# A transformer block in one program: own PSUM banks for the tiles of head and tail, ten more warm-up passes, and another order of the tail's value, turned and output products

## The chip, the cores and the metric

The kernel runs on one core of a Trainium2 chip. The metric is the device time of one execution in microseconds (us), as the median over several executions; less is better. Engine names are those of the profile: PE is TensorE (PEld its weight loads), DVE VectorE, ACT ScalarE, POOL GpSimd, SP the engine that issues the DMAs.

## The reference

Sixteen sequences of 512 tokens with 128 channels pass through half a feed-forward block with spiking neurons, causal attention with 16 heads and ALiBi slopes, and the same half feed-forward block again:

```python
def _L0_ffn_ref(x, W_fc, W_proj):
    h = jnp.square(jax.nn.relu(jnp.einsum('bsd,fd->bsf', x, W_fc)))
    y = jnp.einsum('bsf,df->bsd', h, W_proj)
    def step(mem, _):
        reset = jax.lax.stop_gradient(spike_fn(mem - THRESHOLD))
        mem_new = BETA * mem + y - reset * THRESHOLD
        spk = spike_fn(mem_new - THRESHOLD)
        return (mem_new, spk)
    _, spks = jax.lax.scan(step, mem0, None, length=NUM_STEPS)   # NUM_STEPS = 5
    return jnp.sum(spks, axis=0) / NUM_STEPS
...
x = x + 0.5 * _L0_ffn_ref(_layernorm(x, axis=-1), L0_ffn_W_fc, L0_ffn_W_proj)
x = x + _L0_attn_ref(_layernorm(x, axis=-1), L0_attn_w_qkv, L0_attn_w_out, L0_attn_b_out)
x = x + 0.5 * _L0_ffn_ref(_layernorm(x, axis=-1), L0_ffn_W_fc, L0_ffn_W_proj)
```

## The kernel before, in words

Every engine runs its own program, written out by hand, and the engines meet at semaphores. The work is a software pipeline: batch `b` has eight slots, one for each pair of heads, and each slot has six beats (`BEATS`). `run` gives every engine the same frame: `head()`, eight slots of batch 0, a loop over batches 1 to 14, eight slots of batch 15, `tail()`. In a slot PE makes the score tiles of its pair, turns (transposes) the normalised probabilities of the pair before (`turn`, five turns `T` of four 128x128 transposes, into two `turn_bank`s), multiplies the turned probabilities of the pair before that with the values (`pv`, into `pv_bank`), and does the "side" tiles of the table `SIDE`: projections `q`, `k`, `v`, the transposed layer norms `t1`, `t2`, `t3`, the feed-forward tiles `fc1`/`fc3` (four each) and `y1`/`y3` (two each), and the output projection `out`. ACT takes the exponentials, copies turned tiles to SBUF (`turned_out`) and the value product (`att_out`, once a pair), and reads the side tiles (`high_half`: copy or relu). DVE adds the bias, takes row maxima, reciprocals, squares the relu in head and tail, and does the 13 spiking steps. POOL normalises the probabilities.

PSUM has eight banks: three for scores, two for turned tiles, one spare, one for the value product (`pv_bank`), two for side tiles (`side_bank`). Side tile number `n` of the table goes to `side_bank[n % 2]` wherever it is made, in head and tail too. So a tile waits until the reader of the last tile with the same parity is done (`freed`, `last_user`, and `users` in `chain`).

The head is the first feed-forward block of batch 0, a chain with nothing beside it: `t1`, four `fc1`, two `y1`, the spiking steps in two halves (`block_by_halves`), layer norm, `t2`, then four products `FIRST` (query and key projections of the first two heads, three 128x512 matmuls each, line 374, 375 and 378, reading `queries`), then the first scores. `keep_warm(n)` puts n dummy matmuls on PE (line 512; one fp32 matmul is two passes in the trace, so n reads as x2n there). The last thing before the first slot is a `keep_warm(5)`.

The tail is what is left of batch 15: in slot 7 pair 7 has its scores, pair 6 its turned tiles, pair 5 its value product. `tail()` on PE runs an empty slot `B, 0`, in which the five turns of pair 7 and the value product of pair 6 stand at their beats, with `early(k)` after each beat: `last_out(k, range(6))`, the share of pairs 0 to 5 in output tile k (six 128x128 matmuls, line 483). Slot `B, 1` has the value product of pair 7. Then PE waits for `s_att` and adds the shares of pairs 6 and 7 to all four output tiles; DVE adds the residual to each, layer norm follows, `keep_warm(16)` covers it, and the last feed-forward block runs as a chain: `t3`, `keep_warm(5)`, four `fc3`, two `y3`, spiking steps by halves, and two stores.

A turn waits for the POOL norm of the tiles it needs (`s_norm`) and for the copy of the turn two before it (`s_turned_out`); `pv` waits for the copies of all turned tiles of its pair and for the copy of the previous pair's product (`s_att`).

Of the kernel before, what the change touches and what calls it, by code (L numbers as in the profile page):

```python
# [5 lines left out]
ALU = mybir.AluOpType  # L6
# [4 lines left out]
P = 128  # L11
# [69 lines left out]
def macaron_kernel(nc: bass.Bass, x, w_qkv, w_out, b_out, w_fc, w_proj, out):  # L81
    ctx = ExitStack()
    with ctx:
# [108 lines left out]
        def pair_no(b, p):  # L192
            return b * PAIRS + (p + 1)
# [177 lines left out]
        def _(pe):  # L371
# [115 lines left out]

            def side(n, kind, i, off, b, s, par, last):

                if last:  # L490
                    wait(pe, *last)
                dst = side_bank[n % 2][:, :]
                b, par = b + off, (par + off) % 2
                if kind in "qk":
                    qk_tile(dst, kind, b, (s + 1) % PAIRS, par)
                elif kind == "v":
                    v_tile(dst, s // 2, i, par)
                elif kind in ("t1", "t2", "t3"):
                    norm_turn(dst, int(kind[1]), b)
                elif kind in ("fc1", "fc3"):  # L500
                    fc_tile(dst, int(kind[2]), i, b)
                elif kind in ("y1", "y3"):
                    y_tile(dst, int(kind[1]), i, b)
                else:
                    out_tile(dst, i, b, par)

            first_bank = side_bank + turn_bank

# [23 lines left out]

            def chain(b, names, users=None):

                tiles = [(n, s, kind, i) for n, (s, _, kind, i, off) in enumerate(SIDE) if kind in names]
                users = dict(users or {})
                for n, s, kind, i in tiles:
                    side(n, kind, i, 0, b, s, b % 2, users.get(n % 2))
                    users[n % 2] = freed(kind, i, b, s)
                return users  # L540

            def head():

# [11 lines left out]
                users = chain(0, ("fc1",), {n % 2: freed("t1", 0, 0, 0) for n, x in enumerate(SIDE) if x[2] == "t1"})  # L555
                pe.wait_ge(s_wproj_out, 1)
                users = chain(0, ("y1",), users)
                pe.wait_ge(s_x1, 1)
                keep_warm(9)
                users = chain(0, ("t2",), users)  # L560
                pe.wait_ge(s_xhi[2], 1)
                for m, (h, kind) in enumerate(FIRST):
                    if m < 2:
                        pe.wait_ge(s_wtwice, m + 3)
                        pe.wait_ge(*users[m])
                    product3(first_bank[m][:, :], *[twice_view[:, c:c + P] for c in (weights_twice(kind, low, h) for low in range(2))], xa_hi[:, 0, :], xa_lo[:, 0, :],
                             (s_xlo[2], 1) if m == 0 else None).then_inc(s_dup, 1)
                pe.wait_ge(s_wvlo, 1)
                pe.wait_ge(s_wo, 32)
                keep_warm(5)  # L570

            def tail():

                b, par = B - 1, (B - 1) % 2

                def early(k):
                    if k == 0:
                        pe.wait_ge(s_att, pair_no(b, PAIRS - 3))
                        wait(pe, s_biased, tile_no(b, PAIRS - 1, BEATS - 1))
# [12 lines left out]
                keep_warm(5)  # L592
                chain(b, ("fc3", "y3"), users)

# [4 lines left out]
        def _(dve):  # L599
# [82 lines left out]
            def block_by_halves(dst, src, w, b, done):  # L682

                lead = 5
# [5 lines left out]
                for half in range(2):  # L690
                    tiles = slice(half * NT // 2, (half + 1) * NT // 2)
                    dve.wait_ge(s_spk_half[half], spike_ops * (1 if w == 1 else 2))
                    dve.scalar_tensor_tensor(
                        out=dst[:, tiles, :], in0=spikes[:, half * N // 2:(half + 1) * N // 2].rearrange("p (t c) -> p t c", c=C),
                        scalar=0.5 / STEPS, in1=src[:, tiles, :], op0=ALU.mult,
                        op1=ALU.add).then_inc(s_block_half if half == 0 else done, 1)

# [22 lines left out]

            def low_half(n, kind, i, b, s, par):

                src = side_bank[n % 2][:, :]
                if kind == "q":
# [71 lines left out]
            def head():  # L796
# [6 lines left out]
                normalise(1, x_in[:, 0, :, :], 0)  # L803
                low_half(number("t1"), "t1", 0, 0, 0, 0)

# [20 lines left out]
                weights_low(1, wk_hi, wk_lo)  # L826
                low_half(number("t2"), "t2", 0, 0, 0, 0)
                for m, (h, kind) in enumerate(FIRST):
                    dve.wait_ge(s_dup_hi, m + 1)
                    bank = (side_bank + turn_bank)[m]  # L830
                    if kind == "q":
                        ins = dve.tensor_tensor(q_lo[:, 0, h, :], bank[:, :], q_hi[:, 0, h, :].bitcast(F32), ALU.subtract)
                    else:
                        ins = dve.tensor_tensor(keys[DH:P, 0, h, :], bank[DH:P, :], keys[DH:P, 0, h, :].bitcast(F32), ALU.subtract)
                    ins.then_inc(s_first[h], 1)
                dve.wait_ge(s_alibi, 1)

            def tail():
                for s in range(2):
                    slot(B, s, B % 2, ())  # L840
                b = B - 1
                for t in range(NT):
# [8 lines left out]
                normalise(3, x2, b)  # L851
                low_half(number("t3"), "t3", 0, b, 0, b % 2)
                for i in range(FC):
# [9 lines left out]
        def _(act):  # L863
# [29 lines left out]

            def high_half(n, kind, i, b, s, par):

                src = side_bank[n % 2][:, :]
                if kind in "qk":
# [55 lines left out]
            def chain(b, names):  # L953
                for n, (s, _, kind, i, off) in enumerate(SIDE):
                    if kind in names:
                        high_half(n, kind, i, b, s, b % 2)

            def head():
# [27 lines left out]
                for m, (h, kind) in enumerate(FIRST):  # L986
                    act.wait_ge(s_dup, m + 1)
                    if kind == "q":
                        ins = act.copy(q_hi[:, 0, h, :], (side_bank + turn_bank)[m][:, :])
                    else:  # L990
                        ins = act.copy(keys[:, 0, h, :], (side_bank + turn_bank)[m][:, :])
                    ins.then_inc(s_dup_hi, 1)
# [3 lines left out]
            def tail():  # L996
                for s in range(2):
                    slot(B, s, B % 2, ())
                chain(B - 1, ("t3", "fc3", "y3"))

# [4 lines left out]
        def _(pool):  # L1005
# [57 lines left out]
            def tail():  # L1063
                for s in range(2):
                    slot(B, s, B % 2, ())
                inverse_std(3, B - 1)
# [28 lines left out]
```

## Time and profile before

| what | value |
| --- | --- |
| time, median of 3 runs (lowest to highest) | 1653.11 us (1652.53 to 1654.51) |
| time of the profiled execution | 1654.96 us |
| its span, first to last instruction | 1653.2 us |
| PE busy in the span | 96% |
| DVE, ACT, POOL busy | 71%, 78%, 57% |
| mean granted TensorE clock | 0.989 |

The profiled execution took 1.8 us more than its span and 1.85 us more than the median. Busy shares are means over the whole program; head (until about 41 us) and tail (from about 1610 us) have other limits than the loop. The granted clock is a share of 2.4 GHz; it has two levels here, 1.00 and 0.50.

### The profile page before, as it was taken

The page shows a single profiled execution, that of the slowest core. Times are in us where ns is not written, and L with a number is a line of the kernel's source. Part 1 is how long each engine was busy: PE and PEld are TensorE (multiplying, and loading weights), DVE is VectorE, ACT ScalarE, POOL GpSimd, SP SyncE. Part 2 cuts the span into 40 slices and gives each one's busy share as a digit, 9 for nine tenths or more (in the row PEclk, how much of TensorE's full clock was granted, in tenths as well). Part 3 has the DMA queues.
Part 4 walks back from the last instruction along what each step waited for, and adds up shares of the span by engine and source line. Part 5 has one row for each costly group of instructions (what it writes and reads, how often), then busy time and mean ns, then how long its engine had stood idle before and what let it go on. Part 6 is the DMA issues. An engine that isn't in the chain of part 4 may idle for free.

```text
span 1653.2 us, 34904 instructions
## 1 busy us (share of the span) xinstructions
PE 1584.1 (96%) x10922; PEld 1295.4 (78%) x10922; DVE 1180.7 (71%) x4264; ACT 1294.3 (78%) x3468; POOL 947.8 (57%) x1252
## 2 busy tenths in 40 slices
PE   6899999999999999999999999999999999999996
PEld 5777878788787887878788787887878788787775
DVE  5575785858769586785848769586785858778564
ACT  5688887878878787887878878788887878878782
POOL 2555565656656566565656656566565656656460
PEclk7999999999999999999999999999999999999998
DMA  2454544444545444544444545444544444545430
GB/s 85 86 116 93 114 102 96 100 106 93 122 87 117 90 95 100 116 104 94 102 101 95 122 87 112 91 99 100 116 104 93 104 102 96 113 88 114 96 84 14
DMA packets 80054, 163.17 MB, mean 99 GB/s; under 512 B 12800, under 2 KB 30848, under 8 KB 79744
## 3 DMA queue, kind: packets, MB, share of 16 engines
q1 hardware_dynamic: 79872, 160.94, 44.9%
q8 instruction: 90, 1.47, 0.4%
q14 instruction: 92, 0.75, 0.1%
HBM read 6.88 MB, written 4.19 MB: 7 GB/s over the span
## 4 chain that ended last, share of the span: by engine, by line
PE 78%; DVE 11%; DMA 4%; issue 4%; ACT 1%; SPq 1%; POOL 0%; DVEq 0%; POOLq 0%; ACTq 0%
PE bank L423 13%; PE bank L408 13%; PE bank L394 8%; PE bank L395 8%; PE bank L374 7%; PE bank L468 7%; PE bank L476 6%; PE bank L375 6%; PE bank L378 6%; DMA queries<-queries 4%; DVE negsc L610 2%; DVE drive L670 2%; DVE spikes L667 1%; DVE queries L727 1%; DVE negmem L673 1%
## 5 line engine op out<-in xcount | busy, mean ns | idle before, releaser
L1012 POOL TENSOR_TENSOR prob<-prob,rsum 128x512 f32<-128x512 f32 (+3 forms) x1024 | 761.7, 760 | 633.9 <-DVE rsum L619 632.9
L874 ACT ACTIVATE prob<-negsc,negmax 128x512 f32<-128x512 f32 (+3 forms) x1024 | 575.6, 565 | 108.7 <-DVE negmax L610 103.4
L610 DVE CUSTOM_DVE_ANT_0 negsc<-bank,alibi 128x512 f32<-128x512 f32 (+3 forms) x1024 | 466.4, 474 | 1.0 <-PE bank L395 0.6
L885 ACT COPY probT<-bank 128x512 f32<-128x512 f32 x640 | 362.0, 587 | 63.5 <-PE bank L408 63.5
L394 PE MATMUL bank<-keys,queries 128*128 128x256 f32 (+2 forms) x1024 | 346.7, 350 | 31.3 <-issue 26.1
L619 DVE RECIPROCAL rsum<-sums 128x1 f32<-128x1 f32 (+1 forms) x768 | 121.4, 158 | 353.1 <-PE bank L395 335.7
L408 PE MATMUL bank<-ident,prob 128*128 128x128 f32 x2560 | 364.4, 273 | 1.3 <-POOL prob L1012 1.3
L408 PEld LDWEIGHTS bank<-ident,prob 128*128 128x128 f32 x2560 | 301.0, 140 | 26.1 <-POOL prob L1012 4.8
L395 PE MATMUL bank<-keys,queries 128*128 128x256 f32 (+2 forms) x1024 | 318.6, 325 | 0.0
L423 PE MATMUL bank<-probT,vals 128*64 128x512 f32 (+3 forms) x2048 | 303.9, 439 | 0.7 <-ACT probT L885 0.7
L423 PEld LDWEIGHTS bank<-probT,vals 128*64 128x64 f32 x2048 | 135.5, 136 | 159.7 <-issue 135.4
L394 PEld LDWEIGHTS bank<-keys,queries 128*128 128x128 f32 x1024 | 194.0, 189 | 58.0 <-issue 35.9
L395 PEld LDWEIGHTS bank<-keys,queries 128*128 128x128 f32 x1024 | 194.7, 190 | 13.1
L874 ACT ACTIVATION_READ_ACCUMULATOR prob<-negsc,negmax 128x1 f32 x1024 | 199.0, 194 | 0.0
L892 ACT COPY attT<-bank 128x512 f32<-128x512 f32 x128 | 75.1, 587 | 92.3 <-PE bank L423 92.2
L1018 POOL TENSOR_TENSOR hid<-hid 128x512 f32<-128x512 f32 x120 | 129.9, 1093 | 4.0 <-ACT hid L927 3.8
L468 PE MATMUL bank<-wproj,hid 128*128 128x128 f32 x1024 | 127.5, 278 | 0.7 <-ACT hid L927 0.7
L468 PEld LDWEIGHTS bank<-wproj,hid 128*128 128x128 f32 x1024 | 119.1, 192 | 6.8 <-issue 3.0
L476 PE MATMUL bank<-wo,attT 128*128 128x128 f32 x960 | 117.0, 275 | 0.0
L476 PEld LDWEIGHTS bank<-wo,attT 128*128 128x128 f32 x960 | 113.0, 192 | 1.4 <-issue 0.2
L667 DVE SCALAR_TENSOR_TENSOR spikes<-negmem,spikes 128x512 f32<-128x512 f32 (+1 forms) x136 | 113.1, 834 | 1.2
L734 DVE TENSOR_TENSOR k_lo<-bank,keys 128x512 fp32r<-128x512 f32 x127 | 86.5, 681 | 18.5 <-ACT keys L902 17.8
(102 smaller groups left out, 2221.8 us busy)
## 6 DMA issues: line engine op xcount, KB each, us to landing
queries<-queries SPq DMA_DIRECT2D x381, 256.0 KB, 2.9
keys<-k_lo SPq DMA_DIRECT2D x254, 128.0 KB, 2.7
keys<-keys SPq DMA_DIRECT2D x127, 128.0 KB, 2.3
x_in<-in_L_attn_x_dram SPq DMA_DIRECT2D x16, 256.0 KB, 3.1
out_dram<-x SPq DMA_DIRECT2D x15, 256.0 KB, 2.4
prob<-in_L_attn_w_qkv_dram SPq DMA_DIRECT2D x1, 1536.0 KB, 9.3
wo<-in_L_attn_w_out_dram SPq DMA_DIRECT2D x1, 512.0 KB, 10.3
probT<-in_L_ffn_W_fc_dram SPq DMA_DIRECT2D x1, 256.0 KB, 3.4
```

Of the source, the lines that this page charges most:

```text
L394: pe.matmul(dst, q_hi[:, p % 2, h, rows], keys[:, p % 2, h, 0:width], start=True, stop=False)
L395: mm = pe.matmul(dst, q_lo[:, p % 2, h, rows], keys[:, p % 2, h, 0:width], start=False, stop=True)
L408: mm = pe.transpose(turn_bank[n % 2][:, col:col + P], prob[:, p % 2, h, PCOL[i] + j * P:PCOL[i] + (j + 1) * P], ident[:, :])
L423: mm = pe.matmul(pv_bank[h * DH:(h + 1) * DH, j * P:N], vals[:, (p // 2) % 2, j, (p % 2) * P + h * DH:(p % 2) * P + (h + 1) * DH], probT[: ...
L468: mm = pe.matmul(dst[:, t * C:(t + 1) * C], hid[:, i, rows], wproj[:, i, :], start=(i == 0 and t == 0), stop=(i == FC - 1), skip_group_che ...
L476: mm = pe.matmul(dst[:, 0:C], attT[:, att_at(m, par), t * P:(t + 1) * P], wo[:, m, :], start=(m == 0), stop=(m == PAIRS - 1))
L610: ins = dve.tensor_tensor_reduce(negsc[:, k % 3, col:col + WIDTH[i]], src, alibi[:, 2 * p + h, N - WIDTH[i]:N], 1.0, MASKED, ALU.add, ALU.min,
L667: ins = dve.scalar_tensor_tensor(out=spikes[:, cols], in0=mem[:, cols], scalar=sign * THRESHOLD, in1=spikes[:, cols], op0=fires, op1=ALU.add)
L874: ins = act.activation(prob[:, p % 2, h, PCOL[i]:PCOL[i] + WIDTH[i]], negsc[:, k % 3, col:col + WIDTH[i]], ACT.Exp, bias=negmax[:, p % 2, ...
L885: act.copy(probT[:, turn_slot(p, t), :], turn_bank[(len(TRUNS) * p + t) % 2][:, :]).then_inc(s_turned_out, 1)
L1012: ins = pool.tensor_tensor(pr, pr, rsum[:, p % 2, seg:seg + 1].to_broadcast([P, WIDTH[i]]), ALU.mult)
L1018: pool.tensor_tensor(hid[:, i, :], hid[:, i, :], hid[:, i, :], ALU.mult).then_inc(s_hid[w], 1)
```

## The change

It touches the head and the tail only. In them each tile of the chains gets a bank of its own: `end_bank` gives the transposes `score_bank[2]`, the four `fc` tiles the two turn and the two side banks, the two `y` tiles `score_bank[0]` and `[1]`; `FIRST` uses turn banks, then side banks. The waits for the former readers (`users`) are gone. In the head a `keep_warm(5)` comes in between `t2` and `FIRST`. In the tail PE's order is written out: the value product of pair 6 first, then turns and early outputs in alternation, the value product of pair 7, the shares of pair 6 in all outputs, the wait for `s_att`, the shares of pair 7. ACT's order in the tail follows. `block_by_halves` issues the first half's final operation between steps 9 and 10 of the second half. The core of the diff:

```diff
+        first_bank = turn_bank + side_bank
+
+        def end_bank(kind, i):
+
+            if kind[0] == "t":
+                return score_bank[2]
+            return (turn_bank + side_bank)[i] if kind[:2] == "fc" else score_bank[i]
...
-            def chain(b, names, users=None):
-
-                tiles = [(n, s, kind, i) for n, (s, _, kind, i, off) in enumerate(SIDE) if kind in names]
-                users = dict(users or {})
-                for n, s, kind, i in tiles:
-                    side(n, kind, i, 0, b, s, b % 2, users.get(n % 2))
-                    users[n % 2] = freed(kind, i, b, s)
-                return users
+            def chain(b, names):
+
+                for n, (s, _, kind, i, off) in enumerate(SIDE):
+                    if kind in names:
+                        side(n, kind, i, 0, b, s, b % 2, None, end_bank(kind, i))
...
                 keep_warm(9)
-                users = chain(0, ("t2",), users)
+                chain(0, ("t2",))
+                keep_warm(5)
                 pe.wait_ge(s_xhi[2], 1)
                 for m, (h, kind) in enumerate(FIRST):
                     if m < 2:
                         pe.wait_ge(s_wtwice, m + 3)
-                        pe.wait_ge(*users[m])
...
-                def early(k):
-                    if k == 0:
-                        pe.wait_ge(s_att, pair_no(b, PAIRS - 3))
-                        wait(pe, s_biased, tile_no(b, PAIRS - 1, BEATS - 1))
-                        for n in range(2):
-                            wait(pe, *last_user(len(SIDE) - (len(SIDE) - n) % 2, b, (-1, 0)))
-                    if k < NT:
-                        last_out(k, range(PAIRS - 2), par)
-
-                slot(B, 0, B % 2, (), early)
-                slot(B, 1, B % 2, ())
-                pe.wait_ge(s_att, pair_no(b, PAIRS - 1))
+                six, seven = (b, PAIRS - 2), (b, PAIRS - 1)
+                for j in PVORDER:
+                    pv(*six, j)
+                turn(*seven, 0)
+                wait(pe, s_biased, tile_no(*seven, BEATS - 1))
+                for n in range(2):
+                    wait(pe, *last_user(len(SIDE) - (len(SIDE) - n) % 2, b, (-1, 0)))
+                last_out(0, range(PAIRS - 2), par)
+                turn(*seven, 1)
+                last_out(1, range(PAIRS - 2), par)
+                turn(*seven, 2)
+                turn(*seven, 3)
+                last_out(2, range(PAIRS - 2), par)
+                turn(*seven, 4)
+                last_out(3, range(PAIRS - 2), par)
+                for j in PVORDER:
+                    pv(*seven, j)
                 for t in range(NT):
-                    last_out(t, range(PAIRS - 2, PAIRS), par)
+                    last_out(t, (PAIRS - 2,), par)
+                pe.wait_ge(s_att, pair_no(*seven))
+                for t in range(NT):
+                    last_out(t, (PAIRS - 1,), par)
                 keep_warm(16)
-                users = chain(b, ("t3",), {n: (s_x2, b * NT + NT) for n in range(2)})
+                chain(b, ("t3",))
                 keep_warm(5)
-                chain(b, ("fc3", "y3"), users)
+                chain(b, ("fc3", "y3"))
...
+                def finish(half):
+                    tiles = slice(half * NT // 2, (half + 1) * NT // 2)
+                    dve.wait_ge(s_spk_half[half], spike_ops * (1 if w == 1 else 2))
+                    dve.scalar_tensor_tensor(
...
                     if n >= lead:
                         spike_step(w, b, n - lead, 1)
...
+                    if n == spike_ops + 1:
+                        finish(0)
+                finish(1)
...
             def tail():
-                for s in range(2):
-                    slot(B, s, B % 2, ())
-                chain(B - 1, ("t3", "fc3", "y3"))
+                b = B - 1
+                turned_out(b, PAIRS - 1, 0)
+                att_out(b, PAIRS - 2, b % 2)
+                for t in range(1, len(TRUNS)):
+                    turned_out(b, PAIRS - 1, t)
+                att_out(b, PAIRS - 1, b % 2)
+                chain(b, ("t3", "fc3", "y3"))
```

How PE's instructions stand in the tail, before the change, from the last turns of pair 6 (the `x8`) to the shares of pairs 6 and 7 in the outputs (line 408 is a turn, 483 an output product, 423 the value product; its four rows repeat for pair 7):

```order
5133 L408 MATMUL bank<-ident,prob 128x128 x8
5134 L483 MATMUL bank<-wo,attT 128x128 x6
5135 L408 MATMUL bank<-ident,prob 128x128 x4
5136 L483 MATMUL bank<-wo,attT 128x128 x6
5137 L408 MATMUL bank<-ident,prob 128x128 x4
5138 L483 MATMUL bank<-wo,attT 128x128 x12
5139 L408 MATMUL bank<-ident,prob 128x128 x4
5140 L423 MATMUL bank<-probT,vals 64x512 x2
...
5144 L408 MATMUL bank<-ident,prob 128x128 x8
5145 L423 MATMUL bank<-probT,vals 64x512 x2
...
5149 L483 MATMUL bank<-wo,attT 128x128 x8
```

And with the change, from the same last turns of pair 6 on (lines 415, 490 and 430 are the turn, the output product and the value product there):

```order
5134 L415 MATMUL bank<-ident,prob 128x128 x8
5135 L430 MATMUL bank<-probT,vals 64x512 x2
...
5139 L415 MATMUL bank<-ident,prob 128x128 x4
5140 L490 MATMUL bank<-wo,attT 128x128 x6
5141 L415 MATMUL bank<-ident,prob 128x128 x4
5142 L490 MATMUL bank<-wo,attT 128x128 x6
5143 L415 MATMUL bank<-ident,prob 128x128 x8
5144 L490 MATMUL bank<-wo,attT 128x128 x6
5145 L415 MATMUL bank<-ident,prob 128x128 x4
5146 L490 MATMUL bank<-wo,attT 128x128 x6
5147 L430 MATMUL bank<-probT,vals 64x512 x2
...
5151 L490 MATMUL bank<-wo,attT 128x128 x8
```

The value product of pair 6 has moved from behind the third turn of pair 7 to the front, and four early outputs of six matmuls stand between the turns instead of ahead of them.

PE in the head with the change, from the `y1` tiles to the first product of `FIRST` (line 475 is `y`, 517 the dummy matmul, 458 the transposes of `t2`):

```order
18 L475 MATMUL bank<-wproj,hid 128x128 x16
19 L517 MATMUL bank<-ident 128x128 x9
20 L458 MATMUL bank<-ident,xn 128x128 x4
21 L517 MATMUL bank<-ident 128x128 x5
22 L381 MATMUL bank<-xa_hi,queries 128x512
```

Before the change the row with `x5` is not there, and the first product follows the transposes.

## Rows read from the trace of the kernel before

**Rows 1.** Windows of the head, PE: start and end, PE busy (matmuls), granted clock, DMA share

```profile
34.67:40.13 5.46, 5.46 (x13) 0.50 0.00 0
...
50.80:54.10 3.30, 3.30 (x11) 0.50 0.37 79
```

**Rows 2.** Timeline of PE in the head: start, us, instruction, idle before it and releaser

```profile
13.04 0.50 PE L374 MATMUL bank<-xf_hi,wfc_hi 128*128 128x512 f32 x1
...
27.40 4.21 PE L512 MATMUL bank<-ident 128*128 128x128 f32 x18 [8.79 <-DVE x L693]
32.09 1.09 PE L451 MATMUL bank<-ident,xn 128*128 128x128 f32 x4 [0.49 <-DVE xn L643]
34.67 0.77 PE L374 MATMUL bank<-xa_hi,queries 128*128 128x512 f32 x1 [1.49 <-DVE xa_lo L739]
...
39.93 1.52 PE L512 MATMUL bank<-ident 128*128 128x128 f32 x10
```

**Rows 3.** Timeline of ACT and of DVE in the head, at the first `y1` tile

```profile
16.86 0.37 ACT L936 COPY ysb<-bank 128x256 f32<-128x256 f32 x1 [1.53 <-PE bank L468]
...
14.67 1.38 DVE L808 TENSOR_TENSOR hid<-hid 128x512 f32<-128x512 f32 x2 [0.27 <-ACT hid L927]
```

**Rows 4.** Timeline of PE, three matmul groups of the tail

```profile
1608.74 1.03 PE L408 MATMUL bank<-ident,prob 128*128 128x128 f32 x8
...
1622.19 2.38 PE L423 MATMUL bank<-probT,vals 128*64 128x512 f32 x16 [0.73 <-ACT probT L885]
1625.25 2.05 PE L483 MATMUL bank<-wo,attT 128*128 128x128 f32 x16 [0.68 <-ACT attT L892]
```

**Rows 5.** The chain that ended last, tail: start, us on the chain, what

```profile
1615.03 2.68 PE bank L483 x24
1617.70 0.44 PE bank L408 x4
1618.14 2.30 PE bank L423 x16
...
1635.98 0.23 PE bank L375
```

**Rows 6.** Timeline of ACT and of DVE in the tail, attention part

```profile
1610.89 1.04 ACT L885 COPY probT<-bank 128x512 f32<-128x512 f32 x2
...
1626.00 0.29 DVE L711 TENSOR_TENSOR x<-bank,x1b 128x128 f32<-128x128 f32 x1 [12.89 <-PE bank L483]
1626.45 0.29 DVE L711 TENSOR_TENSOR x<-bank,x1b 128x128 f32<-128x128 f32 x1 [0.16 <-PE bank L483]
```

**Rows 7.** Timeline of PE, ACT and DVE in the last feed-forward block

```profile
1638.09 3.84 PE L468 MATMUL bank<-wproj,hid 128*128 128x128 f32 x32 [0.69 <-ACT hid L927]
...
1634.14 0.60 ACT L927 ACTIVATE hid<-bank 128x512 f32<-128x512 f32 x1 [1.79 <-PE bank L378]
...
1640.18 0.37 ACT L936 COPY ysb<-bank 128x256 f32<-128x256 f32 x1 [2.14 <-PE bank L468]
...
1638.07 0.69 DVE L855 TENSOR_TENSOR hid<-hid 128x512 f32<-128x512 f32 x1 [0.27 <-ACT hid L927]
```

**Rows 8.** Timeline of PE: idle times between 60 and 1600 us, three of 16

```profile
63.94 0.50 PE L394 MATMUL bank<-keys,queries 128*128 128x512 f32 x1 [2.18 <-DMA queries<-queries]
...
825.66 0.77 PE L394 MATMUL bank<-keys,queries 128*128 128x512 f32 x1 [2.29 <-issue]
...
1420.14 0.47 PE L394 MATMUL bank<-keys,queries 128*128 128x512 f32 x1 [1.83 <-issue]
```

**Rows 9.** Timeline of DVE and of SP's queue at the end

```profile
1648.38 0.43 DVE L667 SCALAR_TENSOR_TENSOR spikes<-negmem,spikes 128x256 f32<-128x256 f32 x1
1648.72 0.42 DVE L670 SCALAR_TENSOR_TENSOR drive<-negmem,ysb 128x256 f32<-128x256 f32 x1
1649.18 0.42 DVE L673 SCALAR_TENSOR_TENSOR negmem<-negmem,drive 128x256 f32<-128x256 f32 x1
...
1650.42 0.89 SPq L366 DMA_DIRECT2D out_dram<-x  x2
```

More of the change, by code:

```diff
@@ L486, in last_out, with side @@
                     mm.then_inc(s_out, 1)
-            def side(n, kind, i, off, b, s, par, last):
+            def side(n, kind, i, off, b, s, par, last, bank=None):
                 if last:
                     wait(pe, *last)
-                dst = side_bank[n % 2][:, :]
+                dst = (bank or side_bank[n % 2])[:, :]
                 b, par = b + off, (par + off) % 2
@@ L554, in head @@
                 pe.wait_ge(s_wfc_lo, 1)
-                users = chain(0, ("fc1",), {n % 2: freed("t1", 0, 0, 0) for n, x in enumerate(SIDE) if x[2] == "t1"})
+                chain(0, ("fc1",))
                 pe.wait_ge(s_wproj_out, 1)
-                users = chain(0, ("y1",), users)
+                chain(0, ("y1",))
                 pe.wait_ge(s_x1, 1)
                 keep_warm(9)
-                users = chain(0, ("t2",), users)
+                chain(0, ("t2",))
+                keep_warm(5)
                 pe.wait_ge(s_xhi[2], 1)
@@ L564, in head @@
                         pe.wait_ge(s_wtwice, m + 3)
-                        pe.wait_ge(*users[m])
-                    product3(first_bank[m][:, :], *[twice_view[:, c:c + P] for c in (weights_twice(kind, low, h) for low in range(2))], xa_hi[:, 0, :], xa_lo[:, 0, :],
+                    weights = [twice_view[:, c:c + P] for c in (weights_twice(kind, low, h) for low in range(2))]
+                    product3(first_bank[m][:, :], *weights, xa_hi[:, 0, :], xa_lo[:, 0, :],
                              (s_xlo[2], 1) if m == 0 else None).then_inc(s_dup, 1)
@@ L682, in block_by_halves @@
             def block_by_halves(dst, src, w, b, done):
+                def finish(half):
+                    tiles = slice(half * NT // 2, (half + 1) * NT // 2)
+                    dve.wait_ge(s_spk_half[half], spike_ops * (1 if w == 1 else 2))
+                    dve.scalar_tensor_tensor(
+                        out=dst[:, tiles, :], in0=spikes[:, half * N // 2:(half + 1) * N // 2].rearrange("p (t c) -> p t c", c=C),
+                        scalar=0.5 / STEPS, in1=src[:, tiles, :], op0=ALU.mult,
+                        op1=ALU.add).then_inc(s_block_half if half == 0 else done, 1)
                 lead = 5
@@ L689, in block_by_halves @@
                         spike_step(w, b, n - lead, 1)
[L690 to L696, printed above, removed]
+                    if n == spike_ops + 1:
+                        finish(0)
+                finish(1)
             def finish1(b, par):
@@ L719, in finish3, with low_half @@
                 add_spikes(x3[:, :, :], x2[:, :, :], 3, b, s_x3)
-            def low_half(n, kind, i, b, s, par):
-                src = side_bank[n % 2][:, :]
+            def low_half(n, kind, i, b, s, par, bank=None):
+                src = (bank or side_bank[n % 2])[:, :]
                 if kind == "q":
@@ L826, in head @@
                 weights_low(1, wk_hi, wk_lo)
-                low_half(number("t2"), "t2", 0, 0, 0, 0)
+                low_half(number("t2"), "t2", 0, 0, 0, 0, end_bank("t2", 0))
                 for m, (h, kind) in enumerate(FIRST):
                     dve.wait_ge(s_dup_hi, m + 1)
-                    bank = (side_bank + turn_bank)[m]
+                    bank = first_bank[m]
                     if kind == "q":
@@ L838, in tail @@
             def tail():
-                for s in range(2):
-                    slot(B, s, B % 2, ())
                 b = B - 1
+                for k in range(BEATS - 2, BEATS):
+                    recip(b, PAIRS - 1, k)
                 for t in range(NT):
@@ L892, in att_out, with high_half @@
                 act.copy(attT[:, att_at(p, par), :], pv_bank[:, :]).then_inc(s_att, 1)
-            def high_half(n, kind, i, b, s, par):
-                src = side_bank[n % 2][:, :]
+            def high_half(n, kind, i, b, s, par, bank=None):
+                src = (bank or side_bank[n % 2])[:, :]
                 if kind in "qk":
@@ L988, in head @@
                     if kind == "q":
-                        ins = act.copy(q_hi[:, 0, h, :], (side_bank + turn_bank)[m][:, :])
+                        ins = act.copy(q_hi[:, 0, h, :], first_bank[m][:, :])
                     else:
-                        ins = act.copy(keys[:, 0, h, :], (side_bank + turn_bank)[m][:, :])
+                        ins = act.copy(keys[:, 0, h, :], first_bank[m][:, :])
                     ins.then_inc(s_dup_hi, 1)
@@ L1063, in tail @@
             def tail():
-                for s in range(2):
-                    slot(B, s, B % 2, ())
+                for k in range(BEATS - 2, BEATS):
+                    norm(B - 1, PAIRS - 1, k)
                 inverse_std(3, B - 1)
```

9 lines of the change are left out of this document (3 added, 6 removed).

## The prediction, as it went on record

> **What bounds the kernel now.** I read the page first, then the granted clock by windows, the timeline of PE at both ends, and the chain that ended last. The loop, 96% of the program, is PE's: from 60 to 1600 us PE sits idle for over a microsecond in 16 places only, two of them in [rows 8]. The change doesn't touch it, so what the head and the tail gain or lose goes straight to the end. There PE waits in turn for ACT, DVE and POOL, and each wait has to be priced by itself. I change the time of the profiled execution, 1654.96 us (span 1653.2), by a sum of terms and take the same sum from the median, 1653.11; the 1.85 us between them stay on both sides. A difference within 0.2% (3.3 us) is about what a measurement of this kernel can't tell from no change, and the whole sum here is of that size.
>
> **The change part by part.**
>
> *Head, `fc1` and `y1` in banks of their own.* The third `fc1` tile starts at 13.04 behind a wait for the relu; its first matmul takes 0.50 where one in the stream takes 0.23 on the chain [rows 2, 5]: 0.26 less. The four relus then come a PE tile apart (3 x 0.23 = 0.69), the squares behind them take 1.38 for two [rows 3], also 0.69 each, so nothing piles up. The last square now ends at 14.67 + 1.38 = 16.05 and `ysb` is read at 16.86 [rows 3]; both move by 0.26. Against that stands `finish(0)` between steps 9 and 10: at the end the last step and `finish(1)` then follow each other and depend on each other. DVE's independent neighbours start 0.34 apart (1648.38, 1648.72), dependent ones 0.46 (1648.72, 1649.18) [rows 9]: about 0.1 more. The work is the same. Net gain 0.15; bounds 0 and 0.3.
>
> The Trainium skill (VectorE: DVE Perf Modes, "The DRAIN you can't avoid") says that each operation is followed by a flush of the pipeline whether or not a semaphore stands between. By that the 0.1 would be 0 and the head's term 0.26. The trace disagrees with that reading, by its 0.34 against 0.46, and I go by the trace.
>
> *Head, `keep_warm(5)` behind `t2`.* The clock is low after PE's idle 8.79 us: 18 dummy passes take 4.21 [rows 2], twice the 0.112 of a pass at full speed. It still is in all of `FIRST`: 34.67 to 40.13 at 0.50 [rows 1]. `FIRST` is twelve 128x512 matmuls, 5.46 us: 0.34 of start and 0.427 each. Ten dummy passes at this clock take 10 x 4.21/18 = 2.3 us [rows 2]. `t2` starts at 32.09 - 0.15 = 31.94 and takes 1.1, the dummies end at 35.3: `FIRST` starts 0.65 later than at 34.67, for which it waited for DVE's `xa_lo`. In exchange PE has no idle time from 31.94 on. What does that give? In the trace the clock rose after 3.3 us of work without a gap from 50.80 on [rows 1], and after 5.8 us from 34.67 on (between 40 and 41 us, the dummies after `FIRST`, ten in 1.52, being mostly at full speed [rows 2]). So it rises between 35.2 and 37.7. I take 36.9, nearer the longer value, since this stretch too comes after a long one at 0.50. Then three matmuls run at 0.427 (to 36.9) and nine at 0.23 (2.1), the dummies after them at 0.112 a pass (2.68/24 [rows 5]) take 1.1: first scores at 40.1 in place of 39.93 + 1.52 = 41.45. Gain 1.35 with the 0.15 in it, 1.2 by itself. Bounds: a rise at 35.2 gives 2.0, at 37.7 0.8, no rise before `FIRST` ends loses the 0.65. What stands behind `FIRST` follows: ACT's copy (0.6) and DVE's difference (0.7) of each product keep within the 0.69 to 1.28 of a product, and the first scores need only the first two.
>
> *Tail, order.* PE ends the turns of pair 6 at 1608.74 + 1.03 = 1609.77 [rows 4]. Value product 6 needs their copies, which ACT makes at 1610.89 for 1.04 [rows 6], after exponentials that stay where they are. So it starts at about 1611.98, and PE is idle for 2.2 us. From there at the chain's prices [rows 5] (value product 2.30, turn 0.44, six output matmuls 24 to 2.68, so 1.34): product 6 with 0.1 of start to 1614.38; turn 0 to 14.82; output 0 to 16.16; turn 1 to 16.60; output 1 to 17.94; turns 2 and 3 to 18.82; output 2 to 20.16; turn 4 to 20.60; output 3 to 21.94; product 7 to 24.24. No turn waits: POOL's last norms were what held turn 1 until 1614.37, and each copied turn has 1.3 us or more of output work to be made in. Then the shares of pair 6, eight passes, 0.90, to 25.14. Under them ACT copies product 7 (0.6, to 24.9), so the wait for `s_att`, 0.68 before, is covered; uncovered it would cost 0.6 here. The first output tile is done two passes later, 25.36, and DVE reads it 0.2 later, 1625.6 against 1626.00 [rows 6]. DVE's four residuals came 0.45 apart because PE's four passes did [rows 4, 6]; with two passes each they come at DVE's own pace, with the statistics between them, about 0.2 less in all. Gain 0.6. Bounds: 0.2 (0.1 lost at each of four changes of operation) and 0.8. Behind the new wait for the copy stand turn 0 and output 0, and nobody waits for these.
>
> *Tail, `fc3` and `y3` in banks of their own.* This is the largest term. Before, relu 0 starts at 1634.14, but the first `y3` tile at 1638.09, idle 0.69 for ACT's `hid`, because its bank is that of `fc3` tile 3; the last square, from 1638.07 to 1638.76, isn't what it waits for. `ysb` is read at 1640.18 [rows 7]. With four banks the relus start 0.69 apart: 1634.14, 34.83, 35.52, 36.21, the last done at 36.81; its square done at 37.52. `y3` has done its first three quarters by then. From the last square to the reading of `ysb` the same code takes 16.86 - 16.05 = 0.81 in the head [rows 3]. So 1638.33 in place of 1640.18: gain 1.85. Bounds 1.5 and 2.0.
>
> *Tail, last steps and stores.* `finish(1)` is 0.1 later, by [rows 9]. SP issues two stores in 0.89 from 1650.42; the second issue was behind the first, at about 1650.87. Now the first is issued a microsecond earlier and the second goes at 1650.85 (relative to the old schedule). Nothing either way; bounds -0.1 and +0.3 (the second store's data no longer behind the first's).
>
> Sum: 0.15 + 1.2 + 0.6 + 1.85 + 0 = 3.8. Profiled execution 1651.2, median 1649.3.
>
> **The rivals.**
>
> *The clock falls in the tail.* PE's new idle time of 2.2 us stands against 0.67 before it there. Idle 2.18 (at 63.94) and 2.29 (at 825.66) were each followed by the clock at 0.50 for 3.4 us; thirteen between 1.37 and 1.83, the longest at 1420.14, were not [rows 8]. At 0.50 matmul work takes double, so 3.4 us cost 1.7: gain 2.1, median 1651.0. For it: two out of two. Against it: two is few, and 2.2 is a forecast on an edge. If PE's last turn ends later by 0.3 it is gone. The Trainium skill (TensorE: Matmul & The Clock Gate, "Why this matters for your kernels") warns of idle gaps between bursts of matmuls for this reason; the trace agrees with its 2.18 and 2.29.
>
> *The dummies come too late.* 4.2 us of dummies from 27.40 on did not raise the clock [rows 2]. If neither do those behind `t2`, `FIRST` is 0.65 late and as slow as before: gain 0.15 - 0.65 + 0.6 + 1.85 = 1.95, median 1651.2.
>
> *The banks change nothing in the tail,* because the squares on DVE set the pace: then `ysb` stays near 1640.2, gain 1.95, median 1651.2. Against it: DVE is idle before the squares in the trace [rows 7].
>
> *Slower: the clock falls ahead of product 6 and stays down.* PE then has 13.1 us of work (1612.0 to 1625.1) at half speed, 13.1 more: median 1662. It becomes slower than before from 7.6 us at 0.50 on, which eat the 3.8. For it: from 27.4 to 40.1 us the clock stayed down although PE worked most of the time [rows 1, 2]. Against it: there PE had gaps of 0.49 and 1.49 [rows 2], here none, and at 50.80 the clock was back after 3.3 us [rows 1].
>
> **How the numbers follow.** Forecast (gain 3.8, own range 1648.4 to 1650.4) 0.46; clock falls once in the tail 0.34; dummies too late 0.10; banks nothing 0.04; clock stays down 0.04; the rest 0.02 for mixtures. Predicted is the likeliest, 1649.3. The range takes in the forecast, the fall and the late dummies: 1648.3 to 1651.7. Bound of 0.2%: 1649.8. Faster by more: most of the forecast's chance (0.38) and the fall with a good head (0.08), 0.46. Within: 0.49. Slower: 0.05.
>
> **What would show it.** Right: first scores at about 40.1 and PE's clock up near 37; `ysb` of the tail 4.2 us after relu 0 and not 6.0; value product 6 at about 1612 less the head's gain, with 2.2 us idle ahead; residuals closer than 0.45. Wrong: `FIRST` at 0.50 throughout; a window at 0.50 between 1610 and 1625; product 7 or a turn with idle time ahead of it.

## The result, and the profile after

| | median | lowest to highest | executions |
| --- | --- | --- | --- |
| before | 1652.82 us | 1651.68 to 1654.51 | 6 |
| changed | 1647.42 us | 1644.88 to 1650.69 | 6 |

The ratio is 0.9967, interval 0.9954 to 0.998: 5.4 us faster where 3.8 were forecast, 0.9 us below the range. All measurements on record together give 1653.94 (115 executions of the kernel before) and 1648.14 (17 of the changed one): 5.8 us. The profiled execution took 1647.01, its span 1645.2 against 1653.2, so 8.0 us less; that is a favourable execution, as will be seen.

PE's timeline of the changed kernel in the head (start, us, instruction, idle before it and releaser) answers to [rows 2]:

```profile
26.48 3.71 PE L517 MATMUL bank<-ident 128*128 128x128 f32 x18 [8.91 <-DVE x L697]
31.08 0.66 PE L458 MATMUL bank<-ident,xn 128*128 128x128 f32 x4 [0.89 <-DVE xn L653]
31.58 1.28 PE L517 MATMUL bank<-ident 128*128 128x128 f32 x10
32.61 0.48 PE L381 MATMUL bank<-xa_hi,queries 128*128 128x512 f32 x1
...
36.59 0.48 PE L401 MATMUL bank<-keys,queries 128*128 128x512 f32 x1
```

The first scores come at 36.6 us. In the kernel before it is 41.2:

```profile
41.21 0.48 PE L394 MATMUL bank<-keys,queries 128*128 128x512 f32 x1
```

Windows of the same stretches, to be set beside [rows 1]:

```profile
32.61:35.72 3.11, 3.11 (x17) 1.00 0.00 0
43.20:50.00 6.80, 5.75 (x20) 0.50 0.58 126
1607.10:1625.00 17.90, 17.87 (x148) 1.00 0.06 17
```

`FIRST` ran at 1.00, and the dummies from 26.48 on took 3.71 for 18 passes, not 4.21: the clock rose under them, before `t2`. It fell again in the first slots. In the tail it held in this execution. There PE's timeline answers to [rows 4]:

```profile
1603.83 1.04 PE L415 MATMUL bank<-ident,prob 128*128 128x128 f32 x8
1607.13 2.37 PE L430 MATMUL bank<-probT,vals 128*64 128x512 f32 x16 [2.26 <-ACT probT L899]
...
1617.12 2.38 PE L430 MATMUL bank<-probT,vals 128*64 128x512 f32 x16
```

DVE and ACT in the last block, with the changed kernel ([rows 7] before):

```profile
1626.83 0.69 DVE L753 TENSOR_TENSOR xf_lo<-bank,xf_hi 128x512 fp32r<-128x512 f32 x1 [1.37 <-ACT xf_hi L931]
...
1628.10 2.68 ACT L941 ACTIVATE hid<-bank 128x512 f32<-128x512 f32 x4 [1.31 <-PE bank L385]
1632.31 0.37 ACT L950 COPY ysb<-bank 128x256 f32<-128x256 f32 x1 [1.53 <-PE bank L475]
```

The four relus follow each other without a pause. From relu 0 to `ysb` it is 4.21 us, before 6.04. But relu 0 itself comes 0.58 behind the end of `xf_lo` (1627.52). Before, relu 0 at 1634.14 [rows 7] was 1.07 behind the end of `xf_lo`:

```profile
1632.38 0.69 DVE L739 TENSOR_TENSOR xf_lo<-bank,xf_hi 128x512 fp32r<-128x512 f32 x1 [1.43 <-ACT xf_hi L917]
```

That is where the forecast missed a term.

### The profile page after: what moved, and what is told of

Read it like the earlier page. It is cut to its first block, busy times and chain, and to the rows that moved or that the text cites. A ratio compares the mean times of both kernels' runs of the same rounds, so it can differ in the third digit from the quotient of the medians.

```text
span 1645.2 us, 34916 instructions
## 1 busy us (share of the span) xinstructions
PE 1580.9 (96%) x10932; PEld 1294.8 (79%) x10932; DVE 1180.6 (72%) x4264; ACT 1295.4 (79%) x3468; POOL 948.1 (58%) x1252
## 4 chain that ended last, share of the span: by engine, by line
PE 78%; DVE 11%; DMA 4%; issue 4%; ACT 1%; SPq 1%; POOL 0%; POOLq 0%; DVEq 0%; ACTq 0%
PE bank L430 13%; PE bank L415 13%; PE bank L401 8%; PE bank L402 8%; PE bank L381 7%; PE bank L475 7%; PE bank L483 7%; PE bank L382 6%; PE bank L385 6%; DMA queries<-queries 4%; DVE drive L680 2%; DVE negsc L620 2%; DVE spikes L677 1%; DVE queries L741 1%; DVE negmem L683 1%
## 5 line engine op out<-in xcount | busy, mean ns | idle before, releaser
L401 PEld LDWEIGHTS bank<-keys,queries 128*128 128x128 f32 x1024 | 194.3, 190 | 57.0 <-issue 36.4
```

The lines of the kernel that those rows point to most:

```text
L401: pe.matmul(dst, q_hi[:, p % 2, h, rows], keys[:, p % 2, h, 0:width], start=True, stop=False)
```

## The experiments

"Tail" below is the time from the start of slot 7's last turns (1608.74 before, 1603.83 in the changed kernel) to the end of the span: 44.46 before, 41.37 in the changed kernel.

**The missing wait.** A tile of three products has its second factor split into a high and a low half (`xf_hi`, `xf_lo`; in the head also `xa_hi`, `xa_lo`): ACT makes the high one, DVE the low one behind it. None of the eight banks is spare: three are for scores, two for turned tiles, one for the value product, two for side tiles. In the chains no scores are being made, so `score_bank[2]` is free for the transposes. In the kernel before, `fc` tile 0 lies in the bank of `t1` or `t3`, and the first product of `FIRST` in that of `t2`. The reader that `users` waits for is DVE's low half (`s_xlo`), though the tile's first two matmuls need the high half only (`product3` waits for the low half ahead of its third). With a bank of its own, PE starts on the high half 0.5 us earlier. The first experiment puts that wait back:

```diff
+                        users = (s_xlo[int(kind[2])], b + 1) if kind[:2] == "fc" and i == 0 else None
-                        side(n, kind, i, 0, b, s, b % 2, None, end_bank(kind, i))
+                        side(n, kind, i, 0, b, s, b % 2, users, end_bank(kind, i))
...
+                pe.wait_ge(s_xlo[2], 1)
                 pe.wait_ge(s_xhi[2], 1)
```

> The changed kernel, with one wait put back in three places: PE waits for DVE's low half (xf_lo, xa_lo) ahead of the first fc1 tile, the first fc3 tile and the first product of FIRST, as it did before through the bank of t1, t3 and t2. Theory (the surplus over the predicted 3.8 us comes from these three starts): from the end of xf_lo to the first relu 1.07 us in head and tail in place of 0.58, FIRST's first copy about 0.5 later after xa_lo too, and the time 1.4 to 1.6 us above the changed kernel's 1647.4, so about 1648.9. Rival (the surplus is the clock alone, or the dummy matmuls): the intervals grow but the time stays within 0.5 us of 1647.4.

PE, DVE and ACT of this kernel in the tail:

```profile
1627.17 0.51 PE L381 MATMUL bank<-xf_hi,wfc_hi 128*128 128x512 f32 x1 [0.28 <-DVE xf_lo L755]
...
1626.42 0.69 DVE L755 TENSOR_TENSOR xf_lo<-bank,xf_hi 128x512 fp32r<-128x512 f32 x1 [1.37 <-ACT xf_hi L933]
...
1628.18 2.68 ACT L943 ACTIVATE hid<-bank 128x512 f32<-128x512 f32 x4 [1.79 <-PE bank L385]
```

1.07 us from the end of `xf_lo` to relu 0 again, in head and tail, and the tail 41.90, 0.53 more. The median, 1647.87 (6 executions), is within 0.3 us of the changed kernel's 1648.14 and 0.45 above its first 1647.42. That is what was expected of the rival, intervals longer and the time not; but a median of six doesn't resolve 1.5 us here, so the time decides for neither. The reverse is the kernel before with only `t1`, `t2`, `t3` in `score_bank[2]` (on PE; DVE and ACT read them there):

```diff
                 for n, s, kind, i in tiles:
+                    if kind[0] == "t":
+                        side(n, kind, i, 0, b, s, b % 2, None, score_bank[2])
+                        continue
```

> The kernel before with one edit: only the three transposed tiles t1, t2, t3 go to score_bank[2]; fc, y and FIRST keep their banks and waits. This is the term that the prediction left out, by itself. Theory: from the end of xf_lo to the first relu 0.59 us in place of 1.07 in head and tail, y3's 6.0 us behind relu 0 unchanged, time 1.5 us (three times 0.48) under the kernel before. Rival (the low half was not what PE waited for): the same time as the kernel before.

```profile
1630.41 0.69 DVE L742 TENSOR_TENSOR xf_lo<-bank,xf_hi 128x512 fp32r<-128x512 f32 x1 [1.37 <-ACT xf_hi L920]
...
1631.69 0.60 ACT L930 ACTIVATE hid<-bank 128x512 f32<-128x512 f32 x1 [1.31 <-PE bank L378]
```

0.59 us in both places, tail 43.91 (0.55 less), relu 0 to `ysb` unchanged at 6.04. The median is 1653.20 (12) against 1654.35 (29), 1.15 less, ratio 0.9992 with 0.9979 to 1.0005: right in the trace, not clear of zero in the time.

**Parts of the change.** Without the dummies behind `t2`; with the old order of PE and ACT in the tail; and the kernel before with the banks alone.

```diff
                 chain(0, ("t2",))
-                keep_warm(5)
                 pe.wait_ge(s_xhi[2], 1)
...
-                six, seven = (b, PAIRS - 2), (b, PAIRS - 1)
...
+                slot(B, 0, B % 2, (), early)
+                slot(B, 1, B % 2, ())
```

> The changed kernel without the keep_warm(5) between t2 and FIRST. Theory (dummies are worth little by themselves, FIRST starts early because it no longer waits for xa_lo): FIRST starts no later than with them, time 1647.4 to 1648.4. Rival (the dummies bring the clock up and with it the surplus): FIRST at 0.50 in the profile, time 1649.4 or more.

> The changed kernel with the order of PE and ACT in the tail as before. Predicted for the order alone was 0.6 us: from the start of slot 7's last turns to the start of the last xn 21.1 us in place of 20.5, the idle time ahead of the value product of pair 6 gone, time 1648.0. Rival (the order gives nothing in the median, because its idle time of 2.26 us lets the clock fall in part of the executions): 1647.4 or less, with a smaller spread.

> The kernel before with nothing but the banks of its own for the tiles of head and tail (no dummies behind t2, old order, finish(0) at the end). Theory: 0.26 and 0.48 us in the head's fc1, 0.5 at FIRST, 0.48 at fc3, 1.83 at y3, so 3.5 us less than the kernel before by the waits alone, 1649.3 against 1652.8, and up to 1 us more where the earlier start raises the clock sooner. Rival (banks give only what was predicted for them, 0.26 and 1.85): 1650.7.

Without the dummies 1648.61 (6). In its profile the clock rose at about 30 us and fell again between 33.5 and 36.9, inside `FIRST`; scores at 38.4. The banks alone give 1649.21 (7) against 1653.51 (12), 4.3 us: 3.5 was expected from the waits and up to 1 more from the clock. Its clock was up at `t2` without any dummies behind it, scores at 36.4. So the clock can come up in time without them. By the medians the dummies are worth 0.5 us or nothing.

The profiles side more with the dummies. They stand behind `t2`, with nothing else to hold the clock up in the head, in six profiles (the changed kernel's two, e1, e3, e6, e10), and in all six `FIRST` ran at 1.00. In three of them (e1, e3 and e8, the changed kernel's second) `t2` was still at 0.50, and the clock rose behind it, at 31.4 to 32.4 us. PE of e8:

```profile
30.33 1.12 PE L458 MATMUL bank<-ident,xn 128*128 128x128 f32 x4 [0.40 <-DVE xn L653]
31.24 1.35 PE L517 MATMUL bank<-ident 128*128 128x128 f32 x10
```

Without them `FIRST` was at 0.50 throughout in both profiles of the kernel before, in part in e2 and e9, and at 1.00 in e4 alone. These are few profiles, of kernels that differ in more than the dummies, so this is a sign and no proof.

The old order gives 1648.08 (5). 1648.0 was expected of it, by the changed kernel's first 1647.42; against all 17 of its executions (1648.14) it is the same, although in the traces the last `xn` comes 21.3 us after slot 7's last turns in place of 20.5. What takes back that 0.8 could be the next rival, or the scatter of five executions.

**The clock in the tail.** The changed kernel once more, and with dummies in the new idle time:

```diff
+                pe.wait_ge(s_att, pair_no(b, PAIRS - 3))
+                keep_warm(8)
                 for j in PVORDER:
                     pv(*six, j)
```

> The changed kernel unaltered, beside the three others on the same chip: 1647.4 by the first measurement. With three starts of 0.48 us in the sum and the head's clock up early in part of the executions 4.5 to 6 us under the kernel before; if the first six executions were lucky, 3.8 or less.

> The changed kernel with keep_warm(8), 1.8 us of dummy matmuls, in PE's idle time ahead of the value product of pair 6. Nothing else moves, so the last xn stays 20.5 us behind the start of slot 7's last turns; only a fall of the clock in the tail is excluded. That fall was in one profile of five with this idle time and cost 1.6 us there. If it comes in a fifth to a half of the executions: 0.3 to 0.8 us less than the changed kernel on average, and none of them with the tail's 1.6 us. Rival (the dummies delay the value product): idle time gone, product later, time above the changed kernel's.

1648.21 (11 executions, 1644.82 to 1653.07) and 1648.20 (12, 1645.17 to 1650.74). The first one's profile shows the rival, the fall of the clock in the tail. Window and timeline of PE:

```profile
1607.40:1610.80 3.40, 3.33 (x16) 0.64 0.30 82
...
1607.47 3.72 PE L430 MATMUL bank<-probT,vals 128*64 128x512 f32 x16 [2.25 <-ACT probT L899]
```

Product 6 took 3.7 us in place of 2.4, the last `xn` came at 22.13 in place of 20.52, the tail took 43.0: 1.6 us, forecast 1.7. It happened in one of five profiles with this idle time (2.20 to 2.28 us). The medians with and without the dummies don't differ; 1.6 us in one execution of five would be 0.3 on average, which they can't show.

**A filled idle time.** Output tile 0 ahead of product 6:

```diff
-                for j in PVORDER:
-                    pv(*six, j)
-                turn(*seven, 0)
+                wait(pe, s_att, pair_no(b, PAIRS - 3))
...
                 last_out(0, range(PAIRS - 2), par)
+                for j in PVORDER:
+                    pv(*six, j)
+                turn(*seven, 0)
                 turn(*seven, 1)
```

> The changed kernel with output tile 0's share of pairs 0 to 5 moved ahead of the value product of pair 6, into PE's 2.26 us of idle time. The value product still starts when ACT's copies are done; everything behind it on PE comes 1.34 us earlier, the last xn 19.2 us after the start of slot 7's last turns in place of 20.5, time 1.3 us below the changed kernel's. Rival (POOL's norms or ACT's copies then hold the turns): under 0.5 us, with idle time ahead of a turn.

```profile
1608.02 1.03 PE L415 MATMUL bank<-ident,prob 128*128 128x128 f32 x8
1609.74 1.58 PE L490 MATMUL bank<-wo,attT 128*128 128x128 f32 x12 [0.69 <-issue]
1611.29 2.37 PE L430 MATMUL bank<-probT,vals 128*64 128x512 f32 x16
```

Output 0 stands in the gap, product 6 starts without idle time, the last `xn` 19.15 after the turns, tail 40.08. Median 1646.41 (6), 1.7 under the changed kernel, where 1.3 was expected. The intervals show the gain; six executions between 1645.26 and 1649.84 don't put it clear of the scatter.

**The clock in the head.** Dummies under the spiking steps, in the changed kernel and in the one before, and the latter unaltered for a second profile:

```diff
+                keep_warm(38)
                 pe.wait_ge(s_x1, 1)
-                keep_warm(9)
+                keep_warm(18)
```

> The changed kernel with the clock of the head held up by dummies: keep_warm(38) behind the y1 tiles, under the spiking steps, and keep_warm(18) in place of 9 behind s_x1. If the clock in the head is a matter of where each execution happens to stand when PE takes up work again, this removes it: 1.00 from 10 us to the first scores, these at about 36.6 us as in the changed kernel's profile (which had the clock up in time), and a median 0.5 to 1.5 us below the changed kernel's. Rival (the changed kernel has its clock up in all executions): the same time as the changed kernel.

> The kernel before with the same dummies (38 behind y1, 18 behind s_x1). With the clock out of the comparison, this against e5_clock_up is the change by its waits and its order alone. Theory (three starts by 0.48, y3 and fc1 banks, order, minus the last steps): 4.2 us between them, first scores at 38.1 against 36.6. Rival (the prediction's terms without the clock: 0.15 + 0.6 + 1.85): 2.6 us. Against the kernel before it gains up to 3.1 us in the head (from 41.2 to 38.1) if that one always has FIRST at 0.50, and about 2 us if only in part of the executions.

> The kernel before, unaltered, for a second profile and for its spread. If the clock during FIRST differs from execution to execution, FIRST may be at 1.00 here, with the first scores near 38.5 us in place of 41.2, and the tail's 44.4 us from slot 7's last turns to the end must be the same as in the first profile. Rival (the kernel before always has FIRST at 0.50): scores at 41.2 again.

The kernel before, again: 1654.66 (12), and its profile has `FIRST` at the low clock once more:

```profile
34.75:40.20 5.45, 5.45 (x13) 0.50 0.00 0
```

Scores at 41.3, tail 44.52. With the clock up the kernel before gives 1650.73 (12), 3.7 us less, scores at 38.0. The changed kernel with the same dummies has 1648.80 (8), nothing less than without, where 0.5 to 1.5 less was expected. So most of the kernel before's executions paid for a low clock in `FIRST`, and the changed kernel's mostly did not; `FIRST` at 1.00 in all six profiles above fits that. Between the two lie 1.9 us where 4.2 were expected; in these profiles the clock was at 0.50 for 10.2 us in the first slots of the changed kernel, for 6.8 in the other's. Dummies in the first slots (3, 6, 3 matmuls in slot 0, 8 ahead of slot 2) take that away too. The changed kernel also gets the 8 in the tail, and the kernel before the 5 behind `t2`:

```diff
+                    if isinstance(b, int) and (b, s, k) == (0, 2, 0):
+                        keep_warm(8)
...
+                                if isinstance(b, int) and (b, s) == (0, 0) and (kind, i) in (("v", 0), ("t1", 0), ("v", 1)):
+                                    keep_warm(6 if kind == "t1" else 3)
```

> The changed kernel, its waits and its order untouched, with the clock at 1.00 in head, first slots and tail: dummies 38 and 18 in the head, 3, 6 and 3 in slot 0, 8 ahead of slot 2, 8 in the tail's idle time. To be set against its counterpart made from the kernel before. By the version with the filled gap and the same dummies (1644.2) plus the 1.34 us of output tile 0: 1645.5.

> The kernel before with the same dummies (38 and 18, 5 behind t2, 3, 6, 3 and 8 in the first slots). With the clock the same in both, the difference to e13_changed_clock is the change by waits and order alone. Theory with the three starts that the prediction left out: 1.3 us in the head and 3.1 in the tail, 4.4 us, so 1649.9. The prediction's terms without the clock (0.15, 0.6, 1.85): 2.6 us, so 1648.1. Larger than 4.9 or smaller than 3.9 would leave something unexplained.

> e13_changed_clock once more. If the traces are right (waits and order 1.2 + 3.0 us less than the counterpart), its median is 3.7 to 4.7 us under that of e16_before_clock; if the first pair was right, 2.0 to 3.0.

> e14_before_clock once more, as the other half of the pair. Its profile gives a second loop interval (first scores to slot 7's last turns, 1565.8 in the first); were the loop of this kernel shorter than the other's by 1.5 us, that would be where the rest went.

> One more profile of e13_changed_clock: loop interval 1565 to 1567, tail 41.4 us, first scores 25.5 us behind the end of xf_lo.

> One more profile of e14_before_clock: loop interval 1565 to 1567, tail 44.4 us, first scores 26.8 us behind the end of xf_lo.

The first pair of medians is 1647.10 (6) against 1649.51 (12), 2.4 us where 3.9 to 4.9 were expected; the second 1646.96 (6) against 1650.53 (8, one of 7125 us left out), 3.6. With the single ones 1647.30 of 13 and 1649.99 of 21: 2.7 us. In all six profiles the clock was at 1.00 from 10 to 66 us and in the tail. They show more than 2.7:

| | end of `xf_lo` to first scores | first scores to slot 7's last turns | tail |
| --- | --- | --- | --- |
| changed (e13, e15, e17) | 25.56, 25.54, 25.54 | 1565.1, 1565.7, 1568.3 | 41.43, 41.44, 41.36 |
| before (e14, e16, e18) | 26.78, 26.80, 26.79 | 1565.8, 1565.7, 1566.0 | 44.45, 44.59, 44.45 |

Waits and order are worth 1.24 in the head and 3.1 in the tail, 4.3 us, in every pair of profiles. The stretch between, whose work and order are the same in all, is where executions differ. Most of the loop's rounds take 98.8 us, single ones up to 1.6 more, where the clock falls behind PE's idle time at the start of a round, or this idle time is longer, with no releaser in the profile; the third profile of the changed kernel has three of these. The next version below, with the same work in this stretch, has 1568.1. So it may be that the changed kernel gets more of them, but why it should is open. The spread (means 2.98 us apart, standard errors 0.40 and 0.26) doesn't quite cover it.

**The best version.** Filled gap, dummies in head and first slots:

> A version meant to be the best: the changed kernel with output tile 0 in the tail's idle time, the head's clock held up by 38 and 18 dummies, and dummies in four idle times of the first slots (3, 6 and 3 ahead of side tiles of slot 0, 8 ahead of the first scores of slot 2). Clock 1.00 from 10 us to the tail's end but for the loop's jumps. If each 3.4 us at 0.50 in the first slots costs 1 us or more, it is 2 to 3 us under the changed kernel, about 1645.5; rival (the first slots wait for DVE, POOL and DMAs anyway): as the version with the filled gap alone, 1.3 us under the changed kernel.

The clock was at 1.00 in head, first slots and tail (in the loop it fell twice, for 3.4 us each), tail 40.04. Median 1644.18 (6, 1642.95 to 1646.64), ratio 0.9941 with 0.992 to 0.9962: 10 us under the kernel before, 4 under the changed one; 1645.5 was expected.

## Why the prediction was wrong

- *fc1, y1*: forecast 0.26 for the banks. Relu 0 to `ysb` in the head went from 4.47 to 4.21: 0.26. `finish(0)` costs 0.12 (10.40 to 10.52 from `ysb` to the statistics), forecast 0.1.
- *fc3, y3*: 6.04 to 4.21, 1.83; forecast 1.85. But I held relu 0 where it was. **This is the step that failed in the traces**: "relu 0 starts at 1634.14" and, in the head, "`FIRST` starts 0.65 later than at 34.67, for which it waited for DVE's `xa_lo`". These starts were waits for a bank's reader, and the change removes them too, a term that I put at nothing: 0.48 at `fc1`, 0.48 at `fc3`, 0.5 at `FIRST`, 1.46 in all. The first two are in the traces of both reverse experiments (e1, e9), the third in e1's and in the profiles with the clock held up. It should have been seen from [rows 2], where `FIRST` sits idle for `xa_lo` while only its third matmul reads it.
- *Dummies behind `t2`*: forecast 1.2, by a clock that rises at 36.9. **This term was mis-sized.** The clock rose at 29.5 in the first profile of the changed kernel, under the dummies before `t2`, and at 31.4 in the second, under those behind it; `FIRST` ran at 1.00 in both, and at 0.50 in two profiles of the kernel before. From the end of `xf_lo` to the first scores it was 29.89 us before and 25.56 with the change: 4.33, of which 1.24 are waits and 3.1 the clock. Holding it up is worth 3.7 us to the one kernel and nothing to the other. The 1.2 also began from a wrong reading: 41.45 is the modelled end of the dummies, and the first scores start at 41.21, so 0.24 of the gain was never there. Why the clock comes up in one kernel more often than in the other isn't settled: the dummies behind `t2` may do it, but the banks alone had it up once. The changed kernel also starts its first dummies 0.9 us earlier, and only argument connects that.
- *Order*: forecast 0.6 with product 7 ten microseconds behind product 6 (9.96 forecast, 9.99 measured), idle time 2.2 (2.26). The last `xn` is 0.58 earlier. In the median I can't find it: with the old order it is the same.
- *Last steps and stores*: forecast 0. From `ysb` to the end of the span 13.0 before, 12.9 with the change: the last steps are 0.1 later, and what follows them is 0.2 shorter, which fits a first store that is out of the way. 0.1 gained, inside the bounds.
- *The rivals*: the fall in the tail exists, at its price, in one of five profiles where I gave it 0.34. The clock never stayed down there, the dummies did not come too late in any of six profiles, and the banks did change the tail.

In sum the forecast's 2.6 us without the clock were 4.3 in the traces, and its 1.2 for the clock were 3.1. That is 7.4 together, and the medians show 5.4 to 5.8. With the clock held up in both kernels the time differs by 2.7 only, about the forecast's 2.6, although the three starts that it left out are in the 2.7. Taken by time, the surplus would then be the clock's alone, 5.8 - 2.7 = 3.1 against 1.2. How much of the 1.46 reaches the median, and what in the loop takes back the rest, stays open.

## What to carry to other kernels

A wait that frees a shared bank can hide a second one: when a tile gets its own bank, list every semaphore that its first instruction waited for, and ask of each whether the data need it. Where microseconds count, look at the granted clock behind each idle stretch of TensorE, and try real work or dummies in it: in the kernel before, dummies alone took off 4.0 us (1653.94 to 1649.99), in the changed one those of the head and those of the tail gave nothing by themselves. Read the mechanism of a small change from intervals between two fixed instructions, which agreed here to about 0.1 us where the clock was the same; medians of six scattered by a microsecond. But check the sum against the time: here 4.3 us by intervals were 2.7 in the time.

## What the runs showed of the hardware

The clock's fall after an idle time of PE is not certain. Of the idle times of 2.3 us near 820 us, that of the kernel before (2.29, [rows 8]) was followed by 0.50, and those of its second profile (2.31) and of e13 (2.32) were not; the tail's 2.2 to 2.3 was followed by it in one profile of five. Shorter ones can be followed by it too: in the kernel before none of thirteen between 1.37 and 1.83 was, but in the changed kernel's profile the 1.83 ahead of 325.47 was, and in e17 one of 1.84 ahead of 1415.02. The first of these:

```profile
326.50:329.90 3.40, 3.40 (x12) 0.50 0.75 193
```

The clock's time of rise in the head differed between profiles whose instructions there are the same: 29.5 us in the changed kernel's first profile, 31.4 in its second, 32.4 in e3. Counted from the start of the dummies before `t2` that is 3.0, 5.7 and 6.2 us.
